# Four-layer graph network: eps as a 257th element of the squared rows, and two steps of POOL in other places

**Profile.** How to read it: one execution, slowest core, us unless ns; L and a number is a source line. 1 busy time by engine, 2 the same in 40 slices (tenths; PEclk the granted TensorE clock), 3 DMA queues, 4 the chain that set the end, 5 groups by cost and what they waited for, 6 DMA issues and landing times.

```text
span 92.9 us, 2259 instructions; the slowest of 8 cores (89.9 to 92.9 us)
## 1 busy us (share of the span) xinstructions
PE 86.9 (94%) x778; PEld 77.6 (84%) x778; DVE 68.5 (74%) x208; ACT 65.2 (70%) x177; POOL 50.8 (55%) x122
## 2 busy tenths in 40 slices
PE   5968989999999999989999999998999999999970
PEld 5946979997978889658998988888999899999850
DVE  0068929994999999999997999999999650531260
ACT  5105055479999999977699999979877486845410
POOL 3043602409992189998887778986818978000000
PEclk9999999999999999999999999999999999999998
DMA  0798999910000000000000000000000030000135
GB/s 4 221 263 251 292 240 264 303 33 0 0 7 4 0 11 0 0 4 0 0 7 0 0 0 0 0 4 7 0 0 0 0 113 11 0 0 0 64 105 169
DMA packets 6155, 5.52 MB, mean 59 GB/s; under 512 B 640, under 2 KB 5376, under 8 KB 6144
## 3 DMA queue, kind: packets, MB, share of 16 engines
q1 hardware_dynamic: 6000, 5.12, 19.1%
q10 hardware_dynamic: 144, 0.26, 1.0%
HBM read 4.33 MB, written 1.05 MB: 58 GB/s over the span
## 4 chain that ended last, share of the span: by engine, by line
PE 56%; DVE 22%; issue 5%; POOL 5%; DMA 5%; ACT 4%; DVEq 0%; POOLq 0%; ACTq 0%
PE bank L755 30%; PE score_ps L755 21%; DVE scores_sb L658 5%; DMA x_in<-x 5%; DVE xn L629 3%; DVE x_res L668 2%; DVE a_products L589 2%; DVE u L678 2%; DVE x_res L684 1%; DVE hT_r_lo L643 1%; DVE x_out L737 1%; POOL rstd L365 1%; ACT wh L520 1%; PE score_ps L813 1%; PE bank L813 1%
## 5 line engine op out<-in xcount | busy, mean ns | idle before, releaser
L658 DVE TENSOR_TENSOR scores_sb<-score_ps,adjT 128x1024 f32<-128x1024 f32 x8 | 9.5, 1216 | 1.4 <-PE score_ps L755 1.4
L382 POOL TENSOR_TENSOR rstd<-rstd,minus_half 128x1 f32<-128x1 f32 x16 | 9.0, 563 | 1.3
L509 ACT ACTIVATE scores_sb<-scores_sb 128x1024 f32<-128x1024 f32 x8 | 8.5, 1075 | 0.0
L475 ACT ACTIVATE squared<-xn 128x256 f32<-128x256 f32 x16 | 6.9, 431 | 1.1 <-DVE xn L629 1.0
L629 DVE TENSOR_SCALAR xn<-x_res,sums 128x256 f32<-128x256 f32 x16 | 7.0, 446 | 0.1
L596 DVE BATCH_NORM_STATS2 stats<-x_in 128x6 f32<-128x256 f32 x8 | 3.1, 413 | 5.3 <-DMA x_in<-x 5.3
L493 ACT ACTIVATE uT<-bank,columns_sb 128x256 f32<-128x256 f32 x8 | 3.4, 474 | 5.0 <-PE bank L755 5.0
L434 POOL TENSOR_TENSOR x_res<-x_res,b_sb 128x256 f32<-128x256 f32 x8 | 5.7, 734 | 0.8 <-ACT xn L482 0.8
L482 ACT ACTIVATE xn<-x_res,shift,rstd 128x256 f32<-128x256 f32 x8 | 4.8, 603 | 1.7 <-POOL shift L396 1.7
L755 PE MATMUL score_ps<-zeros 128*128 128x128 f32 x22 | 5.1, 428 | 1.0 <-POOL zeros L341 1.0
L379 POOL TENSOR_SCALAR rstd<-squares 128x1 f32<-128x1 f32 x16 | 3.4, 212 | 4.7 <-ACT squared L475 3.4
(11 more groups left out here) (183 smaller groups left out, 340.5 us busy)
## 6 DMA issues: line engine op xcount, KB each, us to landing
out_x<-x_out SPq DMA_DIRECT2D x8, 128.0 KB, 1.7
x_in<-x SPq DMA_DIRECT2D x3, 256.0 KB, 5.4
W_sb<-w_conv SPq DMA_DIRECT2D x3, 256.0 KB, 6.6
adjT<-adj_t SPq DMA_DIRECT2D x4, 128.0 KB, 6.0
adj_in<-adj SPq DMA_DIRECT2D x4, 128.0 KB, 5.5
Wp_sb<-w_heads ACTq DMA_DIRECT2D x1, 256.0 KB, 4.4
x_in<-x SPq DMA_DIRECT2D x2, 128.0 KB, 4.5
Wg_sb<-w_gcn SPq DMA_DIRECT2D x1, 256.0 KB, 5.2
```

Of the source, the lines that this page charges most:

```text
L382: nc.gpsimd.tensor_tensor(inv_std, inv_std, minus_half[:, 0:1], ALU.pow).then_inc(s_rstd[l], 1)
L475: nc.scalar.activation(squared[s][:, g, :], xn[s][:, g, :], ACT.Square, scale=1.0 / D, accum_out=squares[s][:, g:g + 1]).then_inc(s_square ...
L509: nc.scalar.activation(t, t, ACT.Tanh).then_inc(s_tanh[i], 1)
L658: nc.vector.tensor_tensor(scores_sb[s % SCORE_BUFFERS][:, part(i, HALF), :].rearrange("p r (c n) -> p (r c) n", n=PN), score_ps[:, part(i, ...
```

**Old kernel.**

- time, median of 3 runs: 94.03 us (93.99 to 94.28)
- profiled execution: time: 94.69 us
- profiled execution: span of the slowest core (core 7): 92.9 us
- spans of the 8 cores: 89.9 to 92.9 us
- busy: PE, DVE, ACT, POOL: 94%, 74%, 70%, 55%
- PE idle between 62 and 75 us: 0.28 us
- chain that ended last, by engine: PE 56%, DVE 22%, issue 5%, POOL 5%, DMA 5%, ACT 4%

**Computes.**

```python
def _layernorm(x, axis=-1, eps=1e-05):
    m = jnp.mean(x, axis=axis, keepdims=True)
    v = jnp.var(x, axis=axis, keepdims=True)
    return (x - m) / jnp.sqrt(v + eps)

# x: (64, 128, 256), adj: (64, 128, 128)
h = jnp.maximum(_layernorm(x), 0.0)
x = x + relu(heads: tanh(A * (Xc Xp^T)) Xp)       # 8 heads of 32
h = jnp.maximum(_layernorm(x), 0.0)
x = x + L @ (h @ W + b)                           # L = D^-1/2 (A + I) D^-1/2
h = jnp.maximum(_layernorm(x), 0.0)
x = x + elu(softmax(where(A > 0.5, leaky_relu(e), -9e15), axis=1) @ (h @ W))
h = jnp.maximum(_layernorm(x), 0.0)
x = x + gcn(relu(gcn(relu(gcn(h)))))              # gcn(x) = A @ (x @ W) + b
```

**Change tried.** The centred rows xn get a 257th element, set once by POOL to D sqrt(D EPS); ScalarE squares it with the others, now with the scale D^-0.5, so that the sum holds EPS D^2 already, and POOL's multiply-add falls away. All xn lie in one tensor, with rows of 257 elements. In the last norm the negation of the mean and the product become one operation. In POOL's order the remainder of the first convolution's weights moves from behind the third stream's Laplacian to behind the fourth graph's scale of the third norm (conv1_w_lo), and the last graph's scale of the third norm ahead of one scale of the last norm and one product of probabilities (scale2).

```diff
-    conv1_w_lo=(35.5,),
+    conv1_w_lo=(42.7,),
...
-    scale2=(41.86, 38.29, 40.31, 42.63, 41.08, 44.2, 50.86, 55.73),
+    scale2=(41.86, 38.29, 40.31, 42.63, 41.08, 44.2, 50.86, 54.1),
...
-        squared = sbs("squared", [P, PAIR, D])
+        squared = sbs("squared", [P, PAIR, D + 1])
         shift = sbs("shift", [P, PAIR])
-        xn = sbs("xn", [P, PAIR, D])
+
+        xn_all = sb("xn", [P, STREAMS, PAIR, D + 1])
+        xn = [xn_all[:, s] for s in range(STREAMS)]
...
-            nc.gpsimd.memset(minus_one[:], -1.0)
             nc.gpsimd.memset(ones[:], 1.0)
+            nc.gpsimd.memset(xn_all[:, :, :, D:D + 1], D * math.sqrt(D * EPS))
...
-                    inv_std = rstd[s][:, g:g + 1]
                     pool.wait_ge(s_square[l], nth(f"square{l}", q))
-                    nc.gpsimd.tensor_scalar(inv_std, squares[s][:, g:g + 1], float(D), EPS * D * D, ALU.mult,
-                                            ALU.add).then_inc(s_veps[l], 1)
-                    pool.wait_ge(s_veps[l], nth(f"scale{l}", q))
-                    nc.gpsimd.tensor_tensor(inv_std, inv_std, minus_half[:, 0:1], ALU.pow).then_inc(s_rstd[l], 1)
+                    nc.gpsimd.tensor_tensor(rstd[s][:, g:g + 1], squares[s][:, g:g + 1], minus_half[:, 0:1],
+                                            ALU.pow).then_inc(s_rstd[l], 1)
...
                 nc.gpsimd.tensor_tensor(inv_std, meanvar[s][:, g, 1:2], eps[:, 0:1], ALU.add).then_inc(s_veps[3], 1)
-                nc.gpsimd.tensor_tensor(offset, meanvar[s][:, g, 0:1], minus_one[:, 0:1], ALU.mult).then_inc(s_negmean, 1)
                 pool.wait_ge(s_veps[3], nth("scale3", q))
                 nc.gpsimd.tensor_tensor(inv_std, inv_std, minus_half[:, 0:1], ALU.pow).then_inc(s_rstd[3], 1)
-                pool.wait_ge(s_negmean, nth("scale3", q))
                 pool.wait_ge(s_rstd[3], nth("scale3", q))
-                nc.gpsimd.tensor_tensor(offset, offset, inv_std, ALU.mult).then_inc(s_shift, 1)
+                nc.gpsimd.tensor_scalar(offset, meanvar[s][:, g, 0:1], inv_std, -1.0, ALU.mult,
+                                        ALU.mult).then_inc(s_shift, 1)
...
-                    nc.scalar.activation(squared[s][:, g, :], xn[s][:, g, :], ACT.Square, scale=1.0 / D,
+                    nc.scalar.activation(squared[s][:, g, :], xn[s][:, g, :], ACT.Square, scale=D ** -0.5,
                                          accum_out=squares[s][:, g:g + 1]).then_inc(s_square[l], 1)
...
-                    nc.vector.tensor_scalar(xn[s][:, g, :], x_res[s][:, g, :], float(D), sums[s][:, g:g + 1],
+                    nc.vector.tensor_scalar(xn[s][:, g, 0:D], x_res[s][:, g, :], float(D), sums[s][:, g:g + 1],
                                             ALU.mult, ALU.subtract).then_inc(s_norm[l], 1)
```

More of the change, by code:

```diff
@@ L2 @@
 from concourse import mybir
+import math
 from contextlib import ExitStack
@@ L178, in build @@
         minus_half = sb("minus_half", [P, PAIR])
-        minus_one = sb("minus_one", [P, PAIR])
         ones = sb("ones", [P, PAIR])
@@ L246, in build @@
             "s_stats", "s_var", "s_veps", "s_rstd", "s_norm", "s_square"))
-        s_veps_pair, s_rstd_pair, s_negmean = map(sem, ("s_veps_pair", "s_rstd_pair", "s_negmean"))
+        s_veps_pair, s_rstd_pair = map(sem, ("s_veps_pair", "s_rstd_pair"))
         s_cut_hi, s_cut_lo = (sems(n, 2) for n in ("s_cut_hi", "s_cut_lo"))
@@ L481, in normalise3 @@
                 act.wait_ge(s_shift, nth("scale3", q))
-                nc.scalar.activation(xn[s][:, g, :], x_res[s][:, g, :], ACT.Relu, bias=shift[s][:, g:g + 1],
+                nc.scalar.activation(xn[s][:, g, 0:D], x_res[s][:, g, :], ACT.Relu, bias=shift[s][:, g:g + 1],
                                      scale=rstd[s][:, g:g + 1]).then_inc(s_norm[3], 1)
@@ L619, in normalise0 @@
                     dve.wait_ge(s_rstd_pair, nth("scale0p", s))
-                nc.vector.tensor_scalar(xn[s][:, g, :], x_in[s][:, g, :], meanvar[s][:, g, 0:1],
+                nc.vector.tensor_scalar(xn[s][:, g, 0:D], x_in[s][:, g, :], meanvar[s][:, g, 0:1],
                                         rstd[s][:, g:g + 1], ALU.subtract, ALU.mult).then_inc(s_norm[0], 1)
@@ L911, in conv1_graph @@
             def conv1_graph(q):
+                s, g = divmod(q, PAIR)
                 pe.wait_ge(s_norm[3], nth("normalise3", q))
                 for f in range(KC):
-                    last = by_graphT(bank_of(q)[:, part(f, N)], q, f, flat(xn[q // PAIR]))
+                    last = mm(bank_of(q)[:, part(f, N)], xn[s][:, g, part(f, P)], adjT[s][:, g, :])
                 last.then_inc(s_ah_ps, 1)
```

**Forecast.** The prediction took waits over VectorE to bound the kernel up to 41.6 us, afterwards mostly TensorE. Its sum was 94.03 - 0.4 (moved remainder) - 0.1 (last scale) = 93.5 us, range 92.9 to 94.2.

**Outcome.** Slower: a run takes 1.5% more time than it did.

The kernel became slower: 95.59 us (median of 6 runs, 94.78 to 96.21) against 94.09 us before, a ratio of 1.0146 with a 95% interval of 1.0105 to 1.0186. The profiled execution took 94.78 us, its slowest core (core 7) has a span of 93.0 us.

A forecast was written before the change was run, and what follows sets the result against it.

The forecast's parts named there:

- shorter chains: POOL's chains, 0.28 us less in each of 16 steps: little to gain, as hardly any TensorE work waits for them.
- the moved remainder: First convolution's weights on POOL: without it there VectorE's centring gains about 1.0 us, TensorE 0.36, perhaps 0.5 us.
- the last scale's new place: Last graph's scale on POOL: TensorE's 0.28 us wait goes, probabilities come 0.8 us later; a wash, at best 0.1 us.
- The way to the other side: Next remainder earlier, holding another centring 0.8 us; late probabilities stalling TensorE 0.4 us: 94.4 us; slower had chance 0.13.

**Why the prediction was wrong: shorter chains moved two other remainders onto VectorE's centrings.**

I predicted 93.5 us (92.9 to 94.2); the kernel took 95.59 us against 94.09.

**The main cause.** A remainder of weights on POOL (128x512, 1.27 to 1.30 us) holds up a centring on VectorE (tensor_scalar from SBUF to SBUF, 0.34 us undisturbed) that falls due while it runs: such a centring ends some 0.15 us behind the remainder's end. Before the change one centring on the critical path was held for long (1.35 us, by the first convolution's remainder). With POOL's chains shortened, POOL reached the third layer's remainder 1.0 us earlier and the second convolution's 0.7 us earlier (counted from the first centring, core 6: 6.06 to 5.04 us and 12.91 to 12.19 us), and both now started together with a centring (1.40 and 1.32 us). Before, each had met a later centring near its own end and held it by only 0.3 and 0.1 us. TensorE waited 0.69 and 0.86 us behind the held ones. POOL's rows on core 6, before and then after, where the first centring starts at 28.29 and 27.78 us:

```profile
34.35 1.30 POOL L355 TENSOR_TENSOR Wa_r_lo<-Wa_sb,Wa_r_hi 128x516 fp32r<-128x516 f32 x1
...
41.20 1.28 POOL L355 TENSOR_TENSOR W_r_lo<-W_sb,W_r_hi 128x512 fp32r<-128x512 f32 x1
...
32.82 1.29 POOL L357 TENSOR_TENSOR Wa_r_lo<-Wa_sb,Wa_r_hi 128x516 fp32r<-128x516 f32 x1
...
39.97 1.27 POOL L357 TENSOR_TENSOR W_r_lo<-W_sb,W_r_hi 128x512 fp32r<-128x512 f32 x1
```

Without those two remainders the stretch from the first centring to the last output shrank from 60.82 to 58.79 us; with the third layer's remainder alone made earlier it was 60.22 us; with the same POOL work in other places it was 59.20 us and the kernel 0.9929 (0.9882 to 0.9975) of the kernel before.

The parts, each with its size in that stretch, added one after the other to the 59.80 us of before: shorter chains with the new layout of xn and the shorter last norm +1.17 us (60.97, with three centrings held), the moved remainder -0.62 us (60.35), the last scale's new place +0.47 us (60.82). The sum is +1.02 us. The timed runs say +1.4 us (1.05 to 1.86% of 94.09 us is 1.0 to 1.75 us); what lies beyond 1.02 us is inside that interval and was not traced to anything.

**The step that failed: shorter chains were taken as worth next to nothing, since "hardly any TensorE work waits for them".** That speaks of the chains' results, and I stopped there. A chain that ends earlier also starts whatever stands behind it on POOL earlier. Here that was a remainder, and the table of START does not fix its time against VectorE, only its order on POOL. The chains have no term in my sum (94.03 - 0.4 - 0.1: the 0.4 is the moved remainder, the 0.1 the last scale at best); they cost 1.17 us.

**The moved remainder holds the centring up, and freeing it is worth 0.36 to 0.5 us: right in mechanism.** Beside the short chains the move was worth 0.62 us. Its new place was free as forecast: on core 7 no centring came due between 47.23 and 48.52 us (one that had begun at 46.98 took its usual 0.35 us), and the probabilities behind it began at 49.02 us, for 49.11 before. With the long chains of before it was not: there TensorE waited 0.99 us for probabilities, and the stretch grew by 0.44 us.

**The last scale's new place is a wash: wrong by half a microsecond.** I forecast that the product of probabilities would come 0.8 us later and that TensorE had 0.4 us to spare; it waited 0.55 us. I set against that TensorE's wait of 0.28 us that this scale caused. But with the scale in its old place that wait was gone as well, by the shorter chain. So the move had nothing to win, and it cost 0.47 us.

**The way to the other side was half named.** I wrote that the next remainder might come earlier and hold another centring by 0.8 us, and that late probabilities might stall TensorE by 0.4 us, for 94.4 us in all. Both came (1.32 us in place of 0.34, and 0.55 us), but I gave slower a chance of 0.13 only, and did not think of the remainder in front, which came earlier too. The trace before holds what was needed: on core 7 three multiply-adds of 0.28 us each stood on POOL ahead of that remainder at 36.97 us, and the times of VectorE's centrings stood beside them.

**The layout of xn cost nothing that can be seen.** The centring's median on core 7 is 350 ns before and 347 ns after, and the kernel with rows of 257 elements and other places for the remainders was faster than before.

The Trainium skill says in "SBUF — State Buffer", section "Who interferes with whom", that VectorE and GpSimd share one pair of SBUF ports, that VectorE's copies, casts and tensor_scalar operations can take it, and that whoever comes second waits for the whole instruction. The traces agree: the centrings took 1.32 to 1.40 us in place of 0.34 when a remainder had started just ahead of them. The same section says that an operation with at most one SBUF input, outside those modes, does not contend; the two operations with one input in PSUM beside a remainder, 0.42 us each, agree with that. I did not try a centring in another form at the same place. So the runs show the hold; that the pair of ports is its reason is the page's statement alone.

**What to carry to other kernels.**

When you shorten a chain on an engine that is off the critical path, list what stands behind it on that engine and ask what it will now run beside; here chains 0.28 us shorter per step cost 1.17 us in the stretch, because large POOL operations slid onto VectorE's SBUF-to-SBUF operations. Put large POOL operations where VectorE works from PSUM or is not awaited, and when POOL's speed changes, place them anew. Compare cores by a stretch between two fixed instructions: here the cores of one execution agree within 0.3 us, so that differences of 0.5 us stand out, where the timed runs left an interval of 0.8%.

**What the runs showed of the hardware.**

- A POOL operation of 128x512 or 128x516 holds a VectorE tensor_scalar from SBUF to SBUF (128x256) that comes due while it runs until some 0.15 us behind its own end: 0.34 us became up to 1.40 us. A Laplacian step of 0.61 us right behind a remainder did the same (0.79 us). The profile shows the held instruction as busy and not as a wait.
- VectorE operations with one input in PSUM and one in SBUF ran beside a remainder at their usual 0.42 us.
- In the last norm, the negation dropped by the change saved no time up to the power: it starts 0.28 us behind the start of the addition before (53.05 to 53.33) and 0.27 us after (52.95 to 53.22). The last operation, whose scalar is read from a tensor, takes 0.27 us in place of 0.19.
